# A split token load, zero stores issued from another engine, and a shorter normaliser chain in block attention

**Profiler page.** The page is one execution under the profiler, slowest core; times in us unless marked ns, Lnnn a source line. Parts: engine busy times, 40 slices in busy tenths (PEclk is TensorE's granted clock), DMA queues, the critical chain, the costliest instruction groups (busy, mean ns, idle before and its releaser), DMA issues. The chain is left out here.

```text
span 2987.3 us, 45333 instructions
## 1 busy us (share of the span) xinstructions
PE 2422.4 (81%) x15044; PEld 1806.5 (60%) x15044; DVE 2313.1 (77%) x4758; ACT 1554.1 (52%) x2555; POOL 1275.5 (43%) x877
## 2 busy tenths in 40 slices
PE   4885179941699999999999999999999997249970
PEld 2443168830477777777777777777777775238860
DVE  4535657754699999999999999999999996747762
ACT  2431033311477777777777777777777775013320
POOL 0011610144355555555555555555555554530116
PEclk8987589975799999999999999999999999569995
DMA  4250146632423323223233232232332320126552
GB/s 114 94 187 23 42 152 185 191 106 74 104 53 78 79 64 85 62 67 91 53 78 79 66 82 63 67 91 53 75 83 58 87 55 3 33 96 192 185 160 77
DMA packets 158619, 267.93 MB, mean 90 GB/s; under 512 B 30944, under 2 KB 105312, under 8 KB 158432
## 3 DMA queue, kind: packets, MB, share of 16 engines
q1 hardware_dynamic: 144048, 231.84, 29.4%
q0 software_dynamic: 8192, 16.79, 2.0%
q10 hardware_dynamic: 6192, 16.91, 1.4%
HBM read 120.83 MB, written 46.07 MB: 56 GB/s over the span
## 5 line engine op out<-in xcount | busy, mean ns | idle before, releaser
L1549 POOL TENSOR_TENSOR b_prob<-b_prob,b_weight 128x1024 f32<-128x1024 f32 x512 | 958.9, 1904 | 836.5 <-DVE b_weight L1525 836.5
L1488 DVE TENSOR_REDUCE b_bmax<-b_score 128x16 f32<-128x1024 f32 x512 | 621.4, 1214 | 88.5 <-PE b_score L1363 84.5
L1449 ACT ACTIVATE b_prob<-b_score,b_neg_m 128x1024 f32<-128x1024 f32 x512 | 571.1, 1115 | 168.7 <-DVE b_neg_m L1498 167.4
L1475 DVE TENSOR_REDUCE b_bsum<-b_prob 128x16 f32<-128x1024 f32 x512 | 618.8, 1209 | 0.0
L1439 ACT ACTIVATE b_pT<-b_turn 128x512 f32<-128x512 f32 x1024 | 555.3, 597 | 62.8 <-PE b_turn L1374 52.3
L1374 PE MATMUL b_turn<-ident,b_prob 128*128 128x128 f32 x4096 | 531.3, 273 | 1.0 <-ACT b_pT L1439 1.0
L1374 PEld LDWEIGHTS b_turn<-ident,b_prob 128*128 128x128 f32 x4096 | 477.8, 140 | 72.1 <-issue 3.2
L1363 PE MATMUL b_score<-b_KH,b_QS 128*128 128x512 f32 x1024 | 493.1, 482 | 21.8 <-issue 7.5
L1343 PE MATMUL b_acc<-b_pT,b_V 128*64 128x256 f32 x4096 | 498.5, 385 | 0.0
L1363 PE MATMUL b_score<-b_KL,b_QS 128*128 128x512 f32 x1024 | 406.2, 397 | 0.0
L1343 PEld LDWEIGHTS b_acc<-b_pT,b_V 128*64 128x64 f32 x4096 | 271.2, 136 | 154.0 <-issue 43.1
(11 more groups left out here) (199 smaller groups left out, 2661.6 us busy)
## 6 DMA issues: line engine op xcount, KB each, us to landing
f_e_w<-f_weights SPq DMA_DIRECT2D x80, 776.0 KB, 4.3
b_KH<-b_k_high SPq DMA_DIRECT2D x128, 256.0 KB, 4.2
b_KL<-b_k_low SPq DMA_DIRECT2D x128, 256.0 KB, 4.9
f_sorted<-a_zero ACTq DMA_DIRECT2D x43, 384.0 KB, 4.4
b_hb<-b_hT SPq DMA_DIRECT2D x32, 512.0 KB, 5.1
b_QS<-b_q_high SPq DMA_DIRECT2D x64, 256.0 KB, 3.9
b_QS<-b_q_low SPq DMA_DIRECT2D x64, 256.0 KB, 4.1
f_e_z<-f_sorted SPq DMA_DIRECT2D x82, 128.0 KB, 4.1
```

The costliest lines, as they stand in the source:

```text
L1449: act.activation(prob[r % 4][k][:], score[k % 2][:], ACT.Exp, bias=neg_m[r % 2][:, k:k + 1]).then_inc(prob_ready, 1)
L1475: dve.tensor_reduce(bsum[r % 2][:, k, :], prob[r % 4][k][:].rearrange("p (n c) -> p n c", c=KV_BLOCK), AX, ALU.add).then_inc(sum_ready, 1)
L1488: maxima = chain.mark(dve.tensor_reduce(bmax[r % 2][:, k, :], score[k % 2][:].rearrange("p (n c) -> p n c", c=KV_BLOCK), AX, ALU.max))
L1549: pool.tensor_tensor(tile, tile, weight[r % 2][:, k, :].unsqueeze(2).to_broadcast([P, NB, KV_BLOCK]), ALU.mult).then_inc(scaled, 1)
```

**Old kernel.**

- time, median of 3: 2991.77 us (2990.86 to 2992.06)
- profiled execution: its time, its span: 2990.66 us, 2987.3 us
- busy over the span: TensorE, VectorE, ScalarE, GpSimd: 81%, 77%, 52%, 43%
- 1000 to 1700 us (block attention): TensorE, VectorE, ScalarE, GpSimd busy of 700 us: 682.86, 649.90, 505.11, 389.38 us
- TensorE's granted clock there (share of full speed): 1.00
- GpSimd's product of a tile, mean: 1905 ns
- VectorE in the normaliser chain, mean ns: run_max scan, reciprocal, weight scan, run_sum scan: 677, 542, 292, 281
- product with rise, gap, clamp at 1, clamp at -80: 214, 212, 185, 166

**Task.**

```python
x = x + attn_a(layernorm(x), ...)    # attn = sigmoid(qn @ kn.T / sqrt(D) - log(S))
x = x + experts(layernorm(x), ...)
x = x + attn_b(layernorm(x), Wq, Wk, Wv, Wo)
x = x + experts(layernorm(x), ...)

def step(carry, kv):                 # attn_b, over 16 blocks of 64 keys
    o, m, l = carry
    kj, vj = kv
    s = einsum('bhnqd,bhkd->bhnqk', qb, kj) * scale
    m_new = maximum(m, s.max(axis=-1))
    p = exp(s - m_new[..., None])
    alpha = exp(m - m_new)
    l_new = alpha * l + p.sum(axis=-1)
    o_new = (alpha[..., None] * o + einsum('bhnqk,bhkd->bhnqd', p, vj)) / l_new[..., None]
    return ((o_new, m_new, l_new), None)
```

**Patch.** The small first block goes. SyncE loads x batch by batch, the first batch ahead of the weights and the other three behind them; VectorE waits for the batch that it needs, and GpSimd makes the identity inside the sigmoid attention. The 43 zero stores leave ScalarE's queue and are issued by SyncE, five or six ahead of each expert's store. In block attention the running maximum's scan moves behind the first negated maximum of the slot. The clamp at -80 and the clamp at 1 of the normaliser go; the running sum starts from 2.0e-38 and is inverted at once, still in the slot's first step, and is multiplied in the second step with exp(gap), where before exp(-gap) was multiplied with the sum and the product then clamped and inverted.

```diff
@@ -178,16 +180,26 @@
 
             @block.sync
             def _(sp):
+                def load_tokens(b):
+                    sp.dma_start(X[:, b * TPB:(b + 1) * TPB, :], w["L0_attn_a_x"][b].rearrange("(n p) d -> p n d", p=P)).then_inc(x_loaded[b], 16)
+
+                load_tokens(0)
                 for i, name in enumerate(("Wq", "Wk", "Wv", "Wo")):
                     sp.dma_start(wnat[:, i, :], w["L0_attn_a_" + name]).then_inc(loaded, 16)
                 for i, name in enumerate(("bq", "bk", "bv")):
                     sp.dma_start(bqkv[:, i, :], w["L0_attn_a_" + name].partition_broadcast(P)).then_inc(loaded, 16)
                 sp.dma_start(bo[:], w["L0_attn_a_bo"].partition_broadcast(P)).then_inc(loaded, 16)
                 sp.dma_start(ls[:], w["L0_attn_a_layerscale"].partition_broadcast(P)).then_inc(loaded, 16)
-                fold.sync(sp)
+                for b in range(1, BATCH):
+                    load_tokens(b)
+                fold.sync(sp, clear)
 
             @block.gpsimd
             def _(pool):
+                pool.memset(ident[:], 0.0).then_inc(ident_made, 1)
+                pool.wait_ge(ident_made, 1)
+                pool.affine_select(out=ident[:], in_=ident[:], compare_op=ALU.not_equal, fill=1.0, base=0,
+                                   pattern=[[-1, P]], channel_multiplier=1).then_inc(ident_made, 1)
                 clear.pool(pool)
                 fold.pool(pool)
 
...
@@ -313,7 +325,6 @@
                     for h in range(2):
                         act.wait_ge(pv_done, 16 * b + 15 + h)
                         act.activation(oT[:, h * HALF:(h + 1) * HALF], acc[h][:], ACT.Copy).then_inc(o_ready, 1)
-                clear.act_end(act)
 
             @block.vector
             def _(dve):
@@ -334,6 +345,7 @@
                     qk, more = qkv[b % 2][:, :, 0:2, :], b + 1 < BATCH
                     norm.centre(dve, chain, qk, qk, 2 * TPB, 2 * b + 1, 0)
                     if more:
+                        dve.wait_ge(x_loaded[b + 1], 16)
                         norm.centre(dve, chain, tokens(b + 1), hn[:], TPB, 2 * b + 2, 1)
                     norm.variance(dve, chain, 2 * TPB, 2 * b + 1, 0)
                     if more:
...
@@ -412,15 +425,15 @@
     def pool(self, pool):
         pool.memset(self.zero[:], 0.0).then_inc(self.zeroed, 1)
 
-    def act(self, act, b):
-
-        if b == 0:
-            act.wait_ge(self.zeroed, 1)
-        for n in range(b * self.PIECES // BATCH, (b + 1) * self.PIECES // BATCH):
-            act.dma_start(self.rows[n], self.zero[:]).then_inc(self.cleared, 16)
-
-    def act_end(self, act):
-        act.wait_ge(self.cleared, 16 * self.PIECES)
+    def sync(self, sp, e):
+
+        if e == 0:
+            sp.wait_ge(self.zeroed, 1)
+        for n in range(e * self.PIECES // EXPERTS, (e + 1) * self.PIECES // EXPERTS):
+            sp.dma_start(self.rows[n], self.zero[:]).then_inc(self.cleared, 16)
+
+    def sync_end(self, sp):
+        sp.wait_ge(self.cleared, 16 * self.PIECES)
 
 
 class Fold:
...
@@ -456,6 +469,7 @@
             mine = self.folded.weights[e * P:(e + 1) * P, :]
             sp.dma_start(mine[:, DOWN:WIDE].rearrange("p (c d) -> p c d", d=D), self.w["L0_ffn_Wo"][e].rearrange("(c p) d -> p c d", p=P))\
               .then_inc(self.down_moved, 16)
+            clear.sync(sp, e)
             sp.wait_ge(self.scaled, e + 1)
             sp.dma_start(mine[:, UP:BIAS], self.wg[e % 2][:].rearrange("p a h -> p (a h)")).then_inc(self.stored[e % 2], 16)
             sp.wait_ge(self.bias_ready, e + 1)
@@ -465,6 +479,7 @@
         for i in range(2):
             sp.wait_ge(self.stored[i], 16 * EXPERTS)
         sp.wait_ge(self.down_moved, 16 * EXPERTS)
+        clear.sync_end(sp)
 
     def pool(self, pool):
         pool.wait_ge(self.vec_loaded, self.VECTORS)
...
@@ -1449,8 +1464,8 @@
                             act.activation(prob[r % 4][k][:], score[k % 2][:], ACT.Exp,
                                            bias=neg_m[r % 2][:, k:k + 1]).then_inc(prob_ready, 1)
                         if k == 0 and not (isinstance(sl, int) and sl == 0) and (scores or r == 0):
-                            act.wait_ge(drop_ready, sl)
-                            act.activation(flat(rise), flat(drop), ACT.Exp, scale=-1.0).then_inc(rise_ready, 1)
+                            act.wait_ge(gap_ready, sl)
+                            act.activation(flat(fall), flat(run_max), ACT.Exp).then_inc(fall_ready, 1)
 
                 for u in range(4):
                     high(0, u)
@@ -1487,41 +1502,33 @@
                             dve.wait_ge(scored, 4 * sl + k + 1)
                             maxima = chain.mark(dve.tensor_reduce(bmax[r % 2][:, k, :], score[k % 2][:].rearrange("p (n c) -> p n c", c=KV_BLOCK), AX, ALU.max))
 
-                        if k == 0 and rest:
-                            m_i = chain.mark(dve.tensor_tensor_scan(flat(run_max), flat(first_low), flat(bmax[nr % 2]), 0.0, ALU.add, ALU.max))
                         if k == 1 and rest:
-                            dve.wait_ge(rise_ready, n + 1)
-                            chain.wait(sums)
-                            scaled_sums = chain.mark(dve.tensor_tensor(flat(inv_l), flat(rise), flat(run_sum), ALU.mult))
+                            dve.wait_ge(fall_ready, n + 1)
+                            chain.wait(inverse)
+                            factors = chain.mark(dve.tensor_tensor(flat(inv_l), flat(inv_l), flat(fall), ALU.mult))
                         if scores:
                             chain.wait(maxima)
                             dve.tensor_reduce(neg_m[r % 2][:, k:k + 1], bmax[r % 2][:, k, :], AX, ALU.max, negate=True).then_inc(max_ready, 1)
                         if k == 0 and rest:
+                            m_i = chain.mark(dve.tensor_tensor_scan(flat(run_max), flat(first_low), flat(bmax[nr % 2]), 0.0, ALU.add, ALU.max))
                             block_sums(n, nr, GT - 1)
                             chain.wait(m_i)
-                            gap = chain.mark(dve.tensor_tensor(run_max[:], run_max[:], neg_m[nr % 2][:].unsqueeze(2).to_broadcast([P, GT, NB]), ALU.add))
+                            dve.tensor_tensor(run_max[:], run_max[:], neg_m[nr % 2][:].unsqueeze(2).to_broadcast([P, GT, NB]), ALU.add).then_inc(gap_ready, 1)
                             dve.wait_ge(sum_ready, 4 * n + 4)
-                            sums = chain.mark(dve.tensor_tensor_scan(flat(run_sum), flat(first_zero), flat(bsum[nr % 2]), 0.0, ALU.mult, ALU.add))
-                            chain.wait(gap)
-
-                            dve.tensor_scalar(flat(drop), flat(run_max), -80.0, None, ALU.max).then_inc(drop_ready, 1)
+                            chain.link(dve.tensor_tensor_scan(flat(run_sum), flat(first_least), flat(bsum[nr % 2]), 1.0, ALU.mult, ALU.add))
+                            inverse = chain.mark(dve.reciprocal(flat(inv_l), flat(run_sum)))
                         if k == 1 and before:
                             q = (gr - 1) % GPP
                             b = (g - 1) // (4 * HEADS // 2)
                             Xq = X[:, bass.ds(b * TPB + q * QT, QT), :]
                             dve.wait_ge(wo_done, g)
                             dve.tensor_tensor(Xq, misc[:, 0:QT * D].rearrange("p (q d) -> p q d", d=D), Xq, ALU.add).then_inc(wo_taken, 1)
-                        if k == 1 and rest:
-                            chain.wait(scaled_sums)
-                            l_i = chain.mark(dve.tensor_scalar(flat(run_sum), flat(inv_l), 1.0, None, ALU.max))
                         if k > 0 and scores:
                             block_sums(sl, r, k - 1)
                         if k == 1 and rest:
-                            chain.wait(l_i)
-                            inverse = chain.mark(dve.reciprocal(flat(inv_l), flat(run_sum)))
                             if not (isinstance(sl, int) and sl < 3 and scores):
                                 dve.wait_ge(scaled, 4 * n - 4)
-                            chain.wait(inverse)
+                            chain.wait(factors)
                             dve.tensor_tensor_scan(flat(weight[nr % 2])[:, ::-1], flat(last_one)[:, ::-1], flat(inv_l)[:, ::-1], 0.0,
                                                    ALU.max, ALU.mult).then_inc(weight_ready, 1)
                         made = projected(j, r, k, scores)
@@ -1530,8 +1537,8 @@
 
                 chain.link(dve.memset(first_low[:], 0.0))
                 chain.link(dve.memset(first_low[:, :, 0:1], -BIG))
-                chain.link(dve.memset(first_zero[:], 1.0))
-                chain.link(dve.memset(first_zero[:, :, 0:1], 0.0))
+                chain.link(dve.memset(first_least[:], 1.0))
+                chain.link(dve.memset(first_least[:, :, 0:1], LEAST))
                 chain.link(dve.memset(last_one[:], 0.0))
                 chain.link(dve.memset(last_one[:, :, NB - 1:NB], 1.0))
                 for u in range(4):
```

(17 more changed lines are left out.)

**After the run.** Change in run time: -2.5%.

The kernel takes 2918.2 us, the median of four runs (2914.21 to 2921.19), against 2991.91 us before; the ratio is 0.9751, 95% interval 0.9734 to 0.9768. The gain is about 74 us.

What follows compares the result with a forecast made beforehand. Block attention was taken as bound by TensorE, busy 682.86 of 700 us. Token load 8, zero stores 24 and block attention 17 us sum to 49 us, so 2943 us, 8 times in 10 between 2918 and 2968.

Steps and rivals of the forecast that it cites:

- Block attention: Wait ahead of the product with Wo: weight about 0.7 us sooner takes 0.5 to 0.6 us off, about 17 us.
- The zero stores: First layer, head of each batch: SyncE takes over ScalarE's stores; four batches at 5.4 to 6.5 us, 22 to 26 us.
- The last six stores: First layer's end: at about 0.9 us each they should land before the last batch ends; charged nothing.
- The token load: First layer's start: with a quarter of X ahead of the weights, TensorE's first work comes about 8 us sooner.
- The feared way to a slower kernel: Block attention: 542 ns reciprocal ahead of second tile's maxima; 69 us lost if all 128 slots pay; slower by over 0.2%: 0.03.

Runs made afterwards that it cites:

- the rewritten chain alone: Kernel before with only the normaliser chain rewritten as in the change, run_max scan left ahead of the negated maximum; ratio 0.988 (0.986 to 0.990), about 36 us.

**Why the prediction was right in kind and short in size.**

The prediction said 2943 us, a gain of 49 us, with a range down to 2918; the measured 2918.2 us lies at its very edge, and the gain is 74 us, half as much again. The ways of gaining were named rightly; two of the three terms were too small (17 us that measured about 36, and 24 us that measured about 34) and one too large (8 us, where the difference of two profiles leaves 3.5).

The main cause of the measured outcome is two waits of TensorE that went. In the first layer, the zero stores moved off ScalarE: alone they gave a ratio of 0.9885, about 34 us. In block attention, the weight that is ready 0.75 us sooner, so that VectorE's scan, held up by GpSimd's product, lasts 1.06 us in place of 1.76, and a way from that scan to the small exponential that is 0.29 us shorter: the rewritten chain alone gave a ratio of 0.988, about 36 us.

Block attention: the prediction put the wait ahead of the product with Wo down to a scan that stands behind GpSimd's product, said that moving the scan would not free it, and that an earlier weight would. All three hold. Moving the scan alone gave a ratio of 1.0004 (0.9992 to 1.0015). The rewritten chain with its reciprocal and its product left late, behind the block sums, gave 0.9985, with the wait still 1.10 us, and the whole rewritten chain alone took the wait from 1.22 to 0.17 us. The step that failed is the size: it took 0.5 to 0.6 us off each wait, 17 us in 32 slots, where 1.05 us came off, about 36 us in 34 slots. It had itself found the weight 0.7 us sooner and then discounted it, and it left out that the small exponential comes 0.29 us sooner once the clamp at -80 and the sum's scan no longer stand ahead of it. The two add up: here the idle time shrank by all that was taken off the chain that made it.

The zero stores: 24 us were forecast, four batches at 5.4 to 6.5 us, and alone they gave about 34 us (35.1 us by the end of the first layer in the profiles). The step that failed is taking the idle time of TensorE as the whole price. TensorE's idle time ahead of products that wait for a sigmoid tile shrank from 25.2 to 3.2 us, near the forecast. But the same products also kept TensorE busy for 190.6 us in the kernel before and 176.6 us with the stores alone moved, 14 us less, and its mean granted clock in the layer went from 0.88 to 0.94. One period of the loop shows both. From the second batch's first sigmoid tile to the third's, the kernel before takes 51.7 us and the kernel with the stores alone moved 44.2 us (the periods on either side shrink by 8.9 and 9.2 us). Of these 7.5 us, 6.4 us lie between the last copy of oT and the next sigmoid tile (8.9 against 2.6 us in which ScalarE computes nothing), and the other 1.1 us behind it, where TensorE's granted clock is back at 1.00 only after some products at half speed (0.52 from 168 to 170 us).

The last six stores were charged nothing, and that missed by a little. In the trace after the change they are issued by 212.96 us, and the last update of X ends at 218.57 us; but SyncE, with two stores of folded weights issued behind them, waits for its transfers until 219.2 us. VectorE's idle time between that update and its first work of the next layer is 1.11 us, against 0.32 us in the kernel before, so the layer ends about 0.8 us later for it. Which of the transfers landed last is not shown.

The token load: 8 us were forecast. The first projection does start 7.1 us sooner than before (24.7 to 17.6 us), and 6.8 us sooner than with the stores alone moved, but the first layer ends only 3.5 us sooner than with the stores alone moved (223.2 to 219.7 us). The step that failed is taking the earlier start as the gain of the whole layer. Part of it is given back at once. The timeline of the kernel before and, under it, that of the kernel after show VectorE's subtraction of the mean, with two inputs in SBUF, beside GpSimd's product of the expert weights:

```profile
32.01 3.74 POOL L475 TENSOR_TENSOR a_wg<-a_wbuf,a_eg 128x1024 f32<-128x1024 f32 x2 [19.87 <-DMA a_wbuf<-in_L_ffn_W]
...
40.10 1.23 DVE L93 TENSOR_TENSOR a_hn<-X,a_ln_mean 128x1024 f32<-128x1024 f32 x1
```

```profile
29.67 4.56 POOL L490 TENSOR_TENSOR a_wg<-a_wbuf,a_eg 128x1024 f32<-128x1024 f32 x2 [27.46 <-DMA a_wbuf<-in_L_ffn_W]
...
32.45 2.87 DVE L93 TENSOR_TENSOR a_hn<-X,a_ln_mean 128x1024 f32<-128x1024 f32 x1
```

The same subtraction lasts 2.87 us where it fell on the product, and 1.23 us where the product had ended. That it waits for the product is read from the order alone. Behind it TensorE's wait for the normalised projections is 17.2 us, against 15.7 us with the stores alone moved. Most of the rest is in TensorE's own work: the same products keep it busy for 178.6 us, against 176.6 us, at a mean granted clock of 0.92 against 0.94. Why the clock was lower for longer is not shown, and the load was not run by itself.

The feared way to a slower kernel, a reciprocal that all 128 slots pay for, did not show: with the chain alone, block attention is 36 us shorter although the reciprocal stands ahead of the second tile's maxima. In one slot of the kernel after, the reciprocal ends at 1168.77 us and the second tile's maxima begin at 1168.69, right behind it; so VectorE pays for it there, but TensorE does not wait.

**What to carry to other kernels.**

A VectorE scan of 0.28 us lasted up to 1.77 us here because GpSimd was busy: look for long and short forms of one instruction, and whether the long ones end with a GpSimd instruction. Then move what GpSimd waits for ahead (here a ratio of 0.988), not the instruction that is held up (1.0004). The price of a pause in TensorE is read from the period of the loop, before and after, and not from the idle time alone, for the products behind the pause can run slower as well (here 14 us of slower work beside 22 us of idle time). A row of DMA transfers at the head of a stage is better not issued by an engine for whose first tile others wait: here that was worth about 34 us.

**What the runs showed of the hardware that was not expected.**

Issuing ten stores of 384 KB held ScalarE for 9.27 us, about 0.9 us each, and six of them took SyncE 5.99 us, as long for each. All 43 together took about 36.6 us of issuing on ScalarE in the kernel before and as much on SyncE in the kernel after: the issue cost moved with the stores and did not shrink. The same queue of SyncE carried the expert weights besides, and in the list of TensorE's waits of the first layer none for them is found.

The hold-up between VectorE and GpSimd shows only on some instructions. The scan, with two inputs in SBUF, went from 0.28 to 1.77 us beside GpSimd's products, while VectorE's reductions of 128x1024, with one input, stayed between 1.19 and 1.23 us in all 1024 cases of the kernel before.
